# An accumulating DMA in place of POOL's 1024-wide addition, in a two-layer CIN tower

### Which function is being tuned?

```
e = stack([tbl_f[ids[:, f]] for f in range(32)], axis=1)      # (512, 32, 32)
x0 = prev = e
for W in filters:                                             # (1024, 128), then (4096, 128)
    z = einsum('bhd,bmd->bhmd', x0, prev).reshape(b, h * m, d)
    prev = relu(einsum('bpd,pn->bnd', z, W[0])); outs.append(prev)
z = sum(concatenate(outs, axis=1), axis=-1)                   # (512, 256)
h = relu(concatenate([z, dense_ctx], 1) @ W_top1 + b_top1)
y = relu(h @ W_top2 + b_top2) @ W_top3
```

### Which lines change?

POOL no longer adds the two halves of a step's four product banks. It issues a DMA that adds the upper 1024 columns of the step to the lower 1024, in place in `prod`, and one step later it waits for that DMA and makes the 512-wide sum from the two banks that are left. `gpair` is gone, `prod` grows from two steps to four, a group's last sum and fold move into the first step of the next group, and DVE takes the fold in at step 2 instead of step 1.

```diff
-ACT_RING, DVE_RING, PROD_RING = 2, 4, 2 * ACT_C
+ACT_RING, DVE_RING, PROD_RING = 2, 4, ACT_N
-SUM_N = 2 * D_GROUP
+SUM_N = D_GROUP
...
-        gpair = sb("gpair", [P, 2 * BANK])
...
+        accumulated = [sem(f"accumulated_{c}") for c in range(D_GROUP)]
...
             def add_products(g, c):
-
-                wait(sums, SUM_N * g + 2 * c)
+                pool.wait_ge(products, ACT_N * g + ACT_C * (c + 1))
+                settle()
+                these = prod[:, c * ACT_C:(c + 1) * ACT_C, :].rearrange("p k n -> p (k n)")
+                nc.gpsimd.dma_start(these[:, 0:2 * BANK], these[:, 2 * BANK:4 * BANK], accum_op=ALU.add).then_inc(accumulated[c], 16)
+
+            def finish_sum(g, c):
+                pool.wait_ge(accumulated[c], 16 * (g + 1))
+                settle()
                 if c == 0:
                     wait(folded, g)
-                pool.wait_ge(products, ACT_N * g + ACT_C * (c + 1))
-                both = prod[:, (c % 2) * ACT_C:(c % 2 + 1) * ACT_C, :].rearrange("p k n -> p (k n)")
-                nc.gpsimd.tensor_tensor(out=gpair[:, :], in0=both[:, 0:2 * BANK], in1=both[:, 2 * BANK:4 * BANK],
-                                        op=ALU.add).then_inc(sums, 1)
-                pool.wait_ge(sums, SUM_N * g + 2 * c + 1)
-                nc.gpsimd.tensor_tensor(out=gsum[:, c, :], in0=gpair[:, 0:BANK], in1=gpair[:, BANK:2 * BANK],
+                nc.gpsimd.tensor_tensor(out=gsum[:, c, :], in0=prod[:, c * ACT_C, :], in1=prod[:, c * ACT_C + 1, :],
                                         op=ALU.add).then_inc(sums, 1)
...
                     add_products(g, c)
-                fold(g)
+                    if c:
+                        finish_sum(g, c - 1)
+                    elif not isinstance(g, int) or g > 0:
+                        finish_sum(g - 1, D_GROUP - 1)
+                        fold(g - 1)
...
+            finish_sum(GROUPS - 1, D_GROUP - 1)
+            fold(GROUPS - 1)
...
-                        if i == 0 and (c >= 2 or not first):
-                            act.wait_ge(sums, SUM_N * g + 2 * (c - 2) + 1)
+                        if i == 0 and not first:
+                            act.wait_ge(sums, SUM_N * (g - 1) + c + 1)
...
-                        if c == 1 and not first and k > DVE_C:
-                            finish(g - 1, 1 - parity, tile_before, k - DVE_C - 1)
+                        if c == 2 and not first and k > 2 * DVE_C:
+                            finish(g - 1, 1 - parity, tile_before, k - 2 * DVE_C - 1)
```

### What does the profiler show before the change?

The page is one execution under the profiler, slowest core; times in us unless marked ns, Lnnn a source line. Parts: engine busy times, 40 slices in busy tenths (PEclk is TensorE's granted clock), DMA queues, the critical chain, the costliest instruction groups (busy, mean ns, idle before and its releaser), DMA issues.

```text
span 1121.4 us, 18031 instructions
## 1 busy us (share of the span) xinstructions
PE 929.3 (83%) x3654; PEld 700.2 (62%) x3654; DVE 927.1 (83%) x2423; ACT 656.8 (59%) x2228; POOL 810.2 (72%) x565
## 2 busy tenths in 40 slices
PE   0168888979889789889898898979888898988889
PEld 0036666757667567667575676757666676766665
DVE  4036889988989889889998899979899799999992
ACT  1025567647657576657575665647566666766653
POOL 7745788778788877978797877977667565766662
PEclk9968999989989898999999998989999998999989
DMA  5021111111111111111111011111111111111000
GB/s 149 15 69 58 42 51 50 53 56 48 52 49 37 40 53 49 54 56 47 51 40 48 34 53 54 54 55 31 48 41 45 49 52 52 52 50 42 13 0 1
DMA packets 39095, 53.08 MB, mean 47 GB/s; under 512 B 5185, under 2 KB 17217, under 8 KB 38994
## 3 DMA queue, kind: packets, MB, share of 16 engines
q1 hardware_dynamic: 33570, 49.42, 12.3%
q0 software_dynamic: 4096, 2.11, 1.7%
q10 hardware_dynamic: 1328, 0.66, 0.2%
HBM read 47.98 MB, written 4.20 MB: 47 GB/s over the span
## 4 chain that ended last, share of the span: by engine, by line
PE 28%; DMA 25%; DVE 20%; issue 19%; POOL 3%; SPq 3%; ACT 1%; DVEq 1%; ACTq 0%; POOLq 0%
DMA sb_pairs<-turned_x 22%; DVE sb_acc L707 9%; PE bank L437 7%; PE bank L438 7%; PE bank L441 7%; DVE sb_pairs L640 4%; POOL sb_emb L253 3%; DMA turned_x<-sb_x_t 3%; DVE sb_pairs_lo L646 2%; PE bank L406 2%; SPq L229 2%; PE bank L409 1%; DVE sb_acc L704 1%; ACT sb_prod L574 1%; DVE sb_acc L663 1%
## 5 line engine op out<-in xcount | busy, mean ns | idle before, releaser
L574 ACT ACTIVATE sb_prod<-bank,sb_xs 128x128 f32<-128x128 f32 x2048 | 583.9, 372 | 313.8 <-PE bank L441 284.9
L707 DVE SCALAR_TENSOR_TENSOR sb_acc<-bank,sb_xs,sb_acc 128x128 f32<-128x128 f32 x1792 | 494.1, 338 | 22.6 <-PE bank L441 22.5
L294 POOL TENSOR_TENSOR sb_gpair<-sb_prod 128x1024 f32<-128x1024 f32 x128 | 312.8, 2444 | 234.7 <-ACT sb_prod L574 233.9
L437 PE MATMUL bank<-sb_w_hi,sb_c_hi 128*128 128x512 f32 x1024 | 446.6, 436 | 34.3 <-ACT sb_prod L574 19.1
L438 PE MATMUL bank<-sb_w_lo,sb_c_hi 128*128 128x512 f32 x1024 | 418.2, 408 | 0.0
L441 PE MATMUL bank<-sb_w_hi,sb_c_lo 128*128 128x512 f32 x1024 | 417.3, 407 | 0.0
L437 PEld LDWEIGHTS bank<-sb_w_hi,sb_c_hi 128*128 128x128 f32 x1024 | 204.5, 200 | 110.5 <-DVE sb_acc L707 34.2
L640 DVE TENSOR_TENSOR sb_pairs<-sb_pairs,sb_x_own 128x512 f32<-128x512 f32 x128 | 155.9, 1218 | 104.9 <-DMA sb_pairs<-turned_x 104.7
L438 PEld LDWEIGHTS bank<-sb_w_lo,sb_c_hi 128*128 128x128 f32 x1024 | 204.1, 199 | 53.3 <-issue 13.7
L441 PEld LDWEIGHTS bank<-sb_w_hi,sb_c_lo 128*128 128x128 f32 x1024 | 202.8, 198 | 46.0 <-DVE sb_c_lo L652 0.2
L297 POOL TENSOR_TENSOR sb_gsum<-sb_gpair 128x512 f32<-128x512 f32 x128 | 191.9, 1499 | 10.0
(11 more groups left out here) (68 smaller groups left out, 469.9 us busy)
## 6 DMA issues: line engine op xcount, KB each, us to landing
sb_pairs<-turned_x SPq DMA_DIRECT2D x128, 256.0 KB
sb_x_own<-turned_x SPq DMA_DIRECT2D x32, 256.0 KB
turned_x<-sb_x_t SPq DMA_DIRECT2D x64, 64.0 KB
sb_rows_next<-tbl,sb_ids_next POOLq DMA_INDIRECT x96, 3.3
sb_wt<-W_top SPq DMA_DIRECT2D x2, 512.0 KB, 8.0
sb_emb<-tbl,sb_ids POOLq DMA_INDIRECT x32, 3.8
sb_w0m<-w_a ACTq DMA_DIRECT2D x1, 256.0 KB
sb_w0m_b<-w_b ACTq DMA_DIRECT2D x1, 256.0 KB
```

What stands on the lines that cost most here:

```text
L294: nc.gpsimd.tensor_tensor(out=gpair[:, :], in0=both[:, 0:2 * BANK], in1=both[:, 2 * BANK:4 * BANK], op=ALU.add).then_inc(sums, 1)
L437: nc.tensor.matmul(bank[:, :], hi, w1_hi[:, cols], start=True, stop=False)
L574: last_product = nc.scalar.activation(prod[:, k % PROD_RING, cols], ps_act[k % ACT_RING][:, cols], ACT.Copy, scale=xs[:, slot, c, h:h + 1])
L707: ins = nc.vector.scalar_tensor_tensor(out=half, in0=source, scalar=x_h, in1=half, op0=ALU.mult, op1=ALU.add)
```

### How long did it take before?

| what | value |
|---|---|
| median of 3 runs | 1124.14 us (1122.37 to 1127.34) |
| span of the profiled execution | 1121.4 us |
| PE busy | 929.3 us (83%) |
| DVE busy | 927.1 us (83%) |
| POOL busy | 810.2 us (72%) |
| ACT busy | 656.8 us (59%) |
| moved by DMA | 53.08 MB, mean 47 GB/s |

### What was expected?

The prediction took DVE as the tightest engine, waiting on POOL's sums through ACT and on reloads. Gain 95 us (35 ring, 60 DVE) less 66 (62 reloads, 4 last sum) is about 29 us less: 1095 us, from 1040 to 1165.

### Did it help?

Slower: a run takes 18.9% more time than it did.

The kernel became slower: 1337.95 us (1335.81 to 1338.66) against 1125.57 us before, a ratio of 1.189 with a 95% interval of 1.187 to 1.192, or 212 us more.

A forecast was written before the change was run, and what follows sets the result against it.

The forecast's parts named there:

- the price of the transfers for the reloads of the pairs: In the reloads of the pairs: two transfers fall into each, charged 2 us on each of 31 groups, 62 us.
- The size of a transfer: On the DMA engines: 512 KB is 1.4 us of all engines, about 3 us with the destination read, an estimate.
- The relief of DVE: In DVE's pair products and other tile-wide operations: without POOL's wide addition about 60 us of 125 come back.
- The ring's 35 us: In ACT's waits for POOL's sums: the four-step ring ends them, 17.1 us in 500, about 35 us over the run.
- The other side: Slower kernel: accumulating transfers much slower than plain, or reloads held up 5 us a group, about 1185 us; chance slower 0.32.

### Why was the prediction wrong?

- **The step that failed is the price of the transfers for the reloads of the pairs.** The forecast put 2 us on each of 31 groups, 62 us in all. DVE's wait for the reloads rose from 104.7 to 400.8 us, 296 us or 9.5 us a group. That is the main cause of the loss: with the DMA alone undone, and the ring and the order of the sums left as changed, the kernel took 1130.4 us; with that and the same traffic onto a tile nobody reads, 1318 to 1374 us.
- **The size of a transfer was right, and what follows from it was wrong.** The forecast took 512 KB with the read of the destination as about 3 us of all DMA engines, and two of them in a reload; then it charged 2 us for the two, without a row for so low a price. A transfer measured 2.6 us, three fell into most reloads, and their engine time lengthened the reload in full: its median went from 13.5 to 21.5 us while POOL's queue took 7.7 us of the engines in it. That holds in the runs with other transfers too: with a plain copy of the same bytes POOL's queue took 4.6 us and the reload 18.5 us, and with no transfer beside it the reload was back at 13.7 us. Though a reload alone keeps the engines busy for a quarter of the time, that was no room for the other stream. The Trainium skill, "DMA: Bandwidth & Descriptors", section on queues, rings and completion order, says that an engine serves the queues that have work in turn, packet by packet. The trace agrees in that packets of both queues share the stretch of a reload (36.0% and 16.0% of the engines' time in one) and the reload grows by what the other queue takes, but no row here shows the order in which an engine took them.
- **The rest of the longer wait is about DVE's own freed time.** A rough estimate: 31 reloads longer by 8.0 us are 248 us, and DVE, with 59 us less work, comes that much sooner to wait; together 307 us, near the 296 us measured.
- **The relief of DVE was real, and its size in part luck.** The forecast gave back 60 us of DVE's work when POOL no longer makes the wide addition. DVE's busy time fell by 102 us against the kernel that differs by the DMA alone; against before it fell by 59 us, since the new order had added 43 us (one profiled execution of each). DVE stood still for the reloads instead.
- **The ring's 35 us was not there.** The forecast took four stalls of ACT, 17.1 us from 300 to 800 us, as waits for POOL's sums that a longer ring would end. With the longer ring and POOL's own additions the same stretch has four such stalls, 17.0 us, and with the change three of 14.0 us. In the stall before 499.12 us of the kernel before, the wide addition that ACT's wait is for had ended at 491.83 us, 3 us before ACT stopped at 494.79: POOL was named by the profile, and ACT didn't wait for it. These stalls come once in four groups, and four groups are one pass of ACT's loop; what makes them isn't shown. The kernel with the ring and the later sums alone took 1130.4 us against 1124.7 us.
- **The other side was named, with too small a size.** The forecast's way to a slower kernel was a hold-up of 5 us a group, at 1185 us. It was 9.5 us.
- **Moving the transfers doesn't mend it here.** With the transfers of a group's last three steps issued only after the reload had landed, the reload was back at 13 us on the chain, and the kernel still took 1292 us, while ACT waited 318 us for the sums; with those of the last two steps held back it took 1260 us. Other placements and a longer ring weren't tried.
- **A part that stays open:** PE's busy time rose by 41 us (929.3 to 970.8) while its granted clock fell, in the mean, from 0.94 to 0.87 of full (200 to 1000 us before, 200 to 1200 us after). In one group of the kernel after, PE had sat idle 9.8 us for DVE's pairs, and its next two matmuls of the first layer took 2.07 us, against 1.02 us for such a pair 5 us later (granted clock 0.50 from 642.5 to 646 us and 1.00 from 647 to 652 us, the lower and the upper of its two levels). How much of that cost lies on the path wasn't measured apart from the stalls.

### What carries over to other kernels?

A DMA that keeps the engines busy for a quarter of the time isn't a DMA with room beside it: if its landing is on the critical path, add the whole engine time of every transfer of a second stream that falls into it (here three of 2.6 us, and a reload of 21.5 us instead of 13.5). Before you move work from an engine to DMA, look at who waits on DMA already: DVE waited 105 us for reloads, and that wait took back DVE's relief of 59 us and cost 212 us more. Copying the traffic onto an unused tile, with nothing of the computation waiting for it, prices such a move by itself. And a wait's label is a guess of the profile: before you price a wait, see whether the work that it names had ended before the engine stopped.

### What did the runs show of the hardware?

An accumulating DMA of 512 KB within SBUF (128 rows of 4 KB) landed 4.4 us after its issue clear of the reloads and 8.5 us after it beside them (medians with the transfers of a group's last three steps held until the reload had landed, and with the change). It held each engine 2.6 us in the mean, 0.33 us for a row, an estimate (2.6 us x 16 engines / 128 rows); the plain copy of the same bytes held it 1.43 us, and the accumulation of half the bytes, in as many packets, 1.40 us. POOL's issue took 913 ns with the addition and 569 ns as a plain copy, on this line of the page of the plain copy:

```profile
L291 POOL DMA_DIRECT2D sb_prod<-sb_prod x128 | 72.8, 569 | 523.4 <-ACT sb_prod L581 514.8
```

Some of SP's issues stretched with the traffic too. Of line 229, ns min/median/max, first before and then after, where one issue took up to 8.8 us:

```profile
L229 SPq DMA_DIRECT2D sb_pairs<-turned_x x128: 505/523/2270, 55.6 to 1029.8; - x128
```

```profile
L229 SPq DMA_DIRECT2D sb_pairs<-turned_x x128: 505/531/8843, 56.8 to 1244.6; - x128
```
